# A state-space and feed-forward block on eight cores: the second tile's first norm on a transposed copy of its input

### What does this kernel compute?

```python
# x: [16, 512, 256]; A: [256]; B, W: [256, 256]; b: [256]
def attn(x):                       # a linear state-space layer
    u = einsum('bld,nd->bln', x, B)
    h = scan over l of h[l] = A * h[l-1] + u[l]
    return einsum('bln,on->blo', h, W) + b

def ffn(x):                        # ternary weights in float32, one scale for each output
    h = silu(tlin(x, w1_w, w1_s)) * tlin(x, w2_w, w2_s)     # 256 -> 1024
    h = gelu(tlin(h, h1_w, h1_s))                           # 1024 -> 1024
    h = gelu(tlin(h, h2_w, h2_s))                           # 1024 -> 1024
    return tlin(h, w3_w, w3_s)                              # 1024 -> 256

x = x + layernorm(attn(layernorm(x)))     # layernorm: over the 256 features, no weights
x = x + layernorm(ffn(layernorm(x)))
```

### What was edited?

The second tile's input comes from the host a second time, transposed (`xt`), and is loaded into `xT` (512 KB, by SyncE, behind the input of t1). GpSimd packs mean and reciprocal deviation of t1's 512 tokens into `norm_pair`, stores them to DRAM (`norm_rows`, 4 KB) and loads them back into all 128 partitions (`spread`, 512 KB, in the place of `normed`). VectorE then subtracts and multiplies on `xT` itself (`ln1_turned`), behind the split of mix 4. The old norm, the 8 transposes and the two copies by ScalarE for t1 are gone. Statistics of t1 are computed as before.

```diff
         block = ctx.enter_context(nc.Block())
+        norm_rows = nc.dram_tensor("norm_rows", [P, 2, J], F32, kind="Internal").ap()
+        spread = normed[:, :, :].rearrange("p j d -> p (j d)")
+        by_token = spread.rearrange("p (q a j) -> p a j q", j=J, a=2)
+        xt_blocks = xT[:, :, :].rearrange("p k (j q) -> p k j q", j=J)
...
         @block.sync
+            def load_xt(t):
+                sp.wait_ge(drive_done, KD * half_no(t0_of(t), 1))
+                sp.dma_start(xT[:, :, :], xt).then_inc(xt_loaded, 16)
...
                     for j in range(J):
                         load_x(t1, j)
+                    load_xt(t1)
                     for n in range(PIECES_H1, PIECES):
                         load_w(n)
...
         @block.gpsimd
+            def pair_norm(t):
+                pool.wait_ge(rstd_done[0], block_no(t, J - 1))
+                pool.tensor_copy(norm_pair[:, 0, :], mean_var[:, 0, :, 0]).then_inc(norm_pair_made, 1)
+                pool.tensor_copy(norm_pair[:, 1, :], rstd[:, 0, :]).then_inc(norm_pair_made, 1)
+
+            def spread_norm(t):
+                pool.wait_ge(norm_pair_made, 2 * (t.exact + 1))
+                pool.dma_start(norm_rows, norm_pair[:, :, :]).then_inc(norm_rows_stored, 16)
+                pool.wait_ge(norm_rows_stored, 16 * (t.exact + 1))
+                pool.wait_ge(turn2_done, half_no(Tile(t.exact, 0), 1))
+                pool.dma_start(spread, norm_rows.rearrange("p a j -> (p a j)").partition_broadcast(P)) \
+                    .then_inc(norm_spread, 16)
...
                 for kind in range(3):
                     for j in range(J):
                         rstd_of(kind, t1, j)
+                    if kind == 0:
+                        pair_norm(t1)
+                        spread_norm(t1)
...
         @block.tensor
                     for h in range(2):
-                        if n == TURN1:
+                        if n == DRIVE:
 
                             pe.wait_ge(gelu_done, mix_no(t0, HEAD_MIXES - 1))
-                            turn(t1, h, turn1_done, ln1_out)
-                        if n == DRIVE:
                             for c in range(KD):
                                 drive(t1, h, c)
...
         @block.scalar
-                        if n == TURN1:
-                            turn1_copy(t1, h)
...
         @block.vector
                 def ln1(t, j):
-                    if t.par:
-
-                        dve.wait_ge(turn2_done, half_no(t0, j * 2 // J))
                     normalise(0, t, j, normed, x_io[t.par]).then_inc(ln1_out, 1)
+
+                def ln1_turned():
+                    dve.wait_ge(xt_loaded, 16 * (exact + 1))
+                    dve.wait_ge(norm_spread, 16 * (exact + 1))
+                    for k in range(KD):
+                        dve.tensor_tensor(xt_blocks[:, k], xt_blocks[:, k], by_token[:, 0],
+                                          ALU.subtract).then_inc(xt_centred, 1)
+                    dve.wait_ge(xt_centred, KD * (exact + 1))
+                    for h in range(2):
+                        for k in range(KD):
+                            js = slice(h * J // 2, (h + 1) * J // 2)
+                            mult = dve.tensor_tensor(xt_blocks[:, k, js], xt_blocks[:, k, js], by_token[:, 1, js],
+                                                     ALU.mult)
+                        mult.then_inc(xT_ready, 1)
...
                         if i == STATS1:
                             ln1_stats(t1, j)
-                        if i == LN1:
-                            ln1(t1, j)
...
                 for n in range(MIXES):
                     gelu_split(t0, n)
+                    if n == TURN1:
+                        ln1_turned()
                     if not exact and n in MIX_CHECKS[0]:
                         check_w(MIX_CHECKS[0][n])
```

More of the change, by code:

```diff
@@ L29, in __init__, with ssm_ffn_kernel @@
         self.n = 2 * exact + par
-def ssm_ffn_kernel(nc, x, bw, a_cols, w_all, s_cols, rows, out):
+def ssm_ffn_kernel(nc, x, xt, bw, a_cols, w_all, s_cols, rows, out):
     NT, L, D = x.shape
@@ L113, in ssm_ffn_kernel @@
         y_shift = sb("y_shift", [P, 2, J])
+        norm_pair = sb("norm_pair", [P, 2, J])
         table_seed = sb("table_seed", [P, 1])
@@ L148, in ssm_ffn_kernel @@
         turn1_done = sem("turn1_done")
+        xt_loaded = sem("xt_loaded")
+        norm_rows_stored = sem("norm_rows_stored")
+        norm_spread = sem("norm_spread")
+        norm_pair_made = sem("norm_pair_made")
+        xt_centred = sem("xt_centred")
         xT_ready = sem("xT_ready")
@@ L192, in half_no, with first_no, ln1_no @@
             return 2 * t.n + h + 1
+        def first_no(t, h):
+            return 2 * t.exact + h + 1
         def block_no(t, j):
             return J * t.n + j + 1
+        def ln1_no(t, j):
+            return J * t.exact + j + 1
         def up_no(t, i):
@@ L230, in mix_bank @@
             return side[n] if t.par == 0 and n < HEAD_MIXES else ffn[n % 4]
-        STATS1, LN1 = 13, 14
+        STATS1 = 13
         TURN1, DRIVE, SCAN, READOUT, Y, MID, LN2, TURN2, SETTLE = 4, 5, 5, 6, 6, 7, 8, 10, 11
@@ L254, in _, with t0_of @@
         def _(sp):
+            def t0_of(t):
+                return Tile(t.exact, 0)
             def load_x(t, j):
@@ L291, in one_pass @@
                         load_x(t1, j)
+                    load_xt(t1)
                     for n in range(PIECES_H1, PIECES):
                         load_w(n)
+                if exact:
+                    load_xt(t1)
                 for t in (t0, t1):
@@ L363, in product, with turn @@
                     return pe.matmul(bank, w, lo(op)[:, k, cols], start=False, stop=stop)
-                def turn(t, h, done, ready):
+                def turn(t, h, done, ready, no):
                     for n, j in enumerate(blocks_of(h)):
-                        pe.wait_ge(ready, block_no(t, j))
+                        pe.wait_ge(ready, no(t, j))
                         for k in range(KD):
@@ L478, in one_pass @@
                     pe.wait_ge(ident_made, 3)
-                turn(t0, 0, turn1_done, ln1_out)
+                turn(t0, 0, turn1_done, ln1_out, ln1_no)
                 if not exact:
@@ L487, in one_pass @@
                 bias(1)
-                turn(t0, 1, turn1_done, ln1_out)
+                turn(t0, 1, turn1_done, ln1_out, ln1_no)
                 if not exact:
@@ L497, in one_pass @@
                 keep_warm(WARM[1])
-                turn(t0, 0, turn2_done, ln2_out)
+                turn(t0, 0, turn2_done, ln2_out, block_no)
                 readout(t0, 2)
@@ L504, in one_pass @@
                     if i == SECOND_HALF:
-                        turn(t0, 1, turn2_done, ln2_out)
+                        turn(t0, 1, turn2_done, ln2_out, block_no)
                     up(t0, i)
@@ L526, in one_pass @@
                         if n == TURN2:
-                            turn(t1, h, turn2_done, ln2_out)
+                            turn(t1, h, turn2_done, ln2_out, block_no)
                 if not exact:
@@ L566, in turn1_copy @@
                 def turn1_copy(t, h):
-                    act.wait_ge(turn1_done, half_no(t, h))
+                    act.wait_ge(turn1_done, first_no(t, h))
                     act.activation(xT[:, :, half_cols(h)], attn[h][:, :].rearrange("p (k n) -> p k n", k=KD),
@@ L943 @@
     }
-    in_maps = [{"x_dram": x[c * per_core:(c + 1) * per_core], **shared} for c in range(CORES)]
+    xt = np.ascontiguousarray(x.transpose(0, 2, 1).reshape(B, D // P, P, -1).transpose(0, 2, 1, 3))
+    in_maps = [{"x_dram": x[c * per_core:(c + 1) * per_core], "xt_dram": xt[c * per_core + 1], **shared}
+               for c in range(CORES)]
     nc = bacc.Bacc("TRN2", target_bir_lowering=False, num_devices=CORES)
```

### Where does the old version spend its time?

The page is one execution under the profiler, slowest core; times in us unless marked ns, Lnnn a source line. Parts: engine busy times, 40 slices in busy tenths (PEclk is TensorE's granted clock), DMA queues, the critical chain, the costliest instruction groups (busy, mean ns, idle before and its releaser), DMA issues.

```text
span 191.4 us, 2646 instructions; the slowest of 8 cores (189.5 to 191.4 us)
## 1 busy us (share of the span) xinstructions
PE 181.3 (95%) x966; PEld 103.3 (54%) x966; DVE 128.5 (67%) x317; ACT 57.2 (30%) x104; POOL 21.5 (11%) x47
## 2 busy tenths in 40 slices
PE   7799999999999999999999999999999999999950
PEld 7476877654457654454445555544444444444830
DVE  2549799995599477957996454548889642242791
ACT  3110369235531102133229444621121211322100
POOL 2414320040000042300000000011100000000130
PEclk9789999999999999999999999999999999999997
DMA  5898999999300000000000000000000000000011
GB/s 135 169 260 170 332 304 319 316 324 350 128 0 3 0 0 2 0 3 0 0 0 0 0 3 0 0 0 30 29 29 27 0 0 3 0 0 0 0 60 63
DMA packets 6211, 14.65 MB, mean 77 GB/s; under 512 B 945, under 2 KB 2994, under 8 KB 6194
## 3 DMA queue, kind: packets, MB, share of 16 engines
q1 hardware_dynamic: 6194, 14.44, 25.3%
HBM read 13.39 MB, written 1.05 MB: 75 GB/s over the span
## 4 chain that ended last, share of the span: by engine, by line
PE 87%; DVE 7%; DMA 2%; issue 1%; POOL 0%; ACT 0%; SPq 0%; DVEq 0%
PE ffn L362 31%; PE ffn L363 31%; DVE stats L664 2%; PE attn L378 2%; PE attn L370 2%; PE down L464 2%; PE down L463 2%; PE attn L362 2%; PE down L363 2%; PE attn L363 2%; PE down L362 2%; DMA x_io<-x_dram 2%; PE down L378 2%; PE ffn L390 2%; PE attn L463 1%; PE attn L464 1%
## 5 line engine op out<-in xcount | busy, mean ns | idle before, releaser
L363 PE MATMUL ffn<-h_op,w_f 128*128 128x512 f16 x224 | 84.9, 379 | 0.0
L362 PE MATMUL ffn<-h_op,w_f 128*128 128x512 f16 x224 | 84.9, 379 | 0.0
L610 ACT ACTIVATE full<-ffn,mix_scale 128x512 f32<-128x512 f32 x28 | 19.3, 689 | 80.1 <-PE ffn L363 80.1
L775 DVE TENSOR_SCALAR h_op<-full 128x512 f16<-128x512 f32 x32 | 13.6, 424 | 35.3 <-ACT full L610 35.0
L326 POOL TENSOR_TENSOR rstd<-mean_var,minus_half 128x1 f32<-128x1 f32 x32 | 18.7, 585 | 163.9 <-DVE mean_var L667 163.8
L363 PEld LDWEIGHTS ffn<-h_op,w_f 128*128 128x128 bf16 x224 | 21.9, 98 | 26.1
L362 PEld LDWEIGHTS ffn<-h_op,w_f 128*128 128x128 bf16 x224 | 21.9, 98 | 25.9
L682 DVE SCALAR_TENSOR_TENSOR h_op<-full,h_op 128x512 f16<-128x512 f32 (+1 forms) x56 | 34.3, 612 | 1.3
L363 PE MATMUL ffn<-x_op,w_f 128*128 128x256 f16 (+1 forms) x96 | 26.4, 308 | 0.0
L362 PE MATMUL ffn<-x_op,w_f 128*128 128x256 f16 (+1 forms) x96 | 26.4, 308 | 0.0
L660 DVE TENSOR_REDUCE bad<-w_f 128x1 f32<-128x2048 uint16 x11 | 25.1, 2281 | 0.0
(11 more groups left out here) (83 smaller groups left out, 160.8 us busy)
## 6 DMA issues: line engine op xcount, KB each, us to landing
w_f<-w_dram SPq DMA_DIRECT2D x22, 512.0 KB, 15.5
x_io<-x_dram SPq DMA_DIRECT2D x8, 128.0 KB, 10.0
out_dram<-x_io SPq DMA_DIRECT2D x8, 128.0 KB, 1.9
bw_sb<-bw_dram SPq DMA_DIRECT2D x2, 256.0 KB, 4.0
rows_sb<-rows_dram SPq DMA_DIRECT2D x1, 256.0 KB, 13.3
b_row<-rows_dram SPq DMA_DIRECT2D x1, 1.0 KB
a_sb<-a_dram SPq DMA_DIRECT2D x1, 1.0 KB, 4.5
s_sb<-s_dram SPq DMA_DIRECT2D x1, 16.0 KB, 4.2
```

What stands on the lines that cost most here:

```text
L362: pe.matmul(bank, w, hi(op)[:, k, cols], start=start, stop=False)
L363: return pe.matmul(bank, w, lo(op)[:, k, cols], start=False, stop=stop)
L610: act.activation(full[n % UNIT_BUFS][:, :], mix_bank(t, n)[:, :], ACT.Gelu, scale=mix_scale[:, layer, c:c + 1]).then_inc(gelu_done, 1)
L775: dve.tensor_scalar(hi(op)[part], full[n % UNIT_BUFS][:, :], 2.0 ** power, None, ALU.mult).then_inc(g_hi, 1)
```

### How long did it take before?

| | before |
|---|---|
| time, median of 3 runs | 193.24 us (192.98 to 193.99) |
| time of the profiled execution | 193.7 us |
| its span on the slowest core | 191.4 us (cores: 189.5 to 191.4) |
| TensorE (PE) busy | 181.3 us, 95% |
| VectorE (DVE) busy | 128.5 us, 67% |
| ScalarE (ACT) busy | 57.2 us, 30% |
| GpSimd (POOL) busy | 21.5 us, 11% |
| PE busy in 20 to 40, 40 to 100, 100 to 180 us | 19.67, 60.00, 80.00 us |
| share of TensorE in the chain that ended last | 87% |

### What was expected?

The prediction took TensorE, busy without a gap from 20 to 180 us, to bound the kernel. Its sum was 193.24 - 0.87 + 2.3 + 0.1 = 194.8 us, range 193.6 to 196.8.

### Did it help?

The edit cost 2.5% of the run time.

| | before | with the change |
|---|---|---|
| time, median of 4 runs | 193.62 us (192.98 to 195.66) | 198.84 us (197.71 to 199.56) |
| ratio | | 1.0246, 95% interval 1.0154 to 1.0338 |
| profiled execution | 193.7 us | 199.56 us |
| its span on the slowest core | 191.4 us | 197.6 us (cores: 192.6 to 197.6) |
| start of mix 4 to start of mix 6, by core | 11.23 to 11.24 us | 14.10 to 16.88 us |

The kernel became slower, by 5.2 us between the medians (4.8 us by the ratio, 3.0 to 6.5 by its interval), outside the predicted range. The ratios leave out executions in which the cores of one die ran longer at a lower granted clock; the medians take all. From the page of the kernel after: the span, PE's busy tenths and granted clock in 40 slices of 4.9 us, and the transfers (KB each, median us from issue to landing).

A forecast was written before the change was run, and what follows sets the result against it.

The forecast's parts named there:

- 0.87 us for the eight transposes: On TensorE, the second tile's first norm: removing its eight pipelined transposes saves 54.53 - 53.66 = 0.87 us.
- ScalarE's copies and the old norm: On ScalarE and VectorE: the copies and the old norm's 1.37 us fall away, but neither holds TensorE.
- a weight check: On VectorE after the split of mix 4: the check starts at 57.40 us, and only then comes the new norm.
- the one wait that it named: On TensorE before the drive products: idle from 57.1 to about 59.4 us, until the first half of xT is there.
- the second half of the norm: On VectorE: follows 0.7 us later, inside the first half's 1.7 us of drive products, and costs nothing.
- 2.3 us and 0.1 for semaphores: At the drive products: TensorE idle for 59.4 - 57.1 = 2.3 us, plus 0.1 us for semaphores.
- 0.65 us for 512 columns and 0.36 for 256: On VectorE, first half of xT: two subtractions and two multiplications, 2 x 0.65 + 2 x 0.36 = 2.0 us.
- 14.2 us: Store and spread of 512 KB: time from the statistics' end at 43.2 us until needed at 57.4; expected in time.
- Its bad case: Spread waits 15.5 us like a queued weight piece, lands at 58.7 and adds 1.3 us: 196.1 us.
- The way out that it named: First tile's last hidden blocks and following mixes start earlier if VectorE paces them: 194.8 - 1.4 = 193.4 us.

### Why was the prediction wrong?

Predicted were 194.8 us, with a range of 193.6 to 196.8; measured were 198.84 us. The direction was right, and the price, 1.6 us, was less than a third of the 5.2 us measured.

- **What the change saves.** The prediction took 0.87 us for the eight transposes, by the distance of the starts around them and not by their durations, and gave ScalarE's copies and the old norm no value. That agrees with what was seen: with nearly all of the new arithmetic left out, the kernel took 193.53 us against 193.47, with TensorE waiting 0.9 us; 0.87 us saved, against 1.08 us by which the drive products started late and 0.07 us by which they took longer (3.53 against 3.46), gives 0.28 us, and the stretch from mix 4 to mix 6 grew by 0.29 (11.52 against 11.23 us).
- **Where the cost would lie.** It said that the norm would stand behind a weight check and the split of mix 4 on VectorE, and that TensorE would wait at the drive products. It did, on all eight cores, at the one wait that it named. That the second half of the norm would cost nothing held as well: TensorE went from the first half's products to the second's without a wait.
- **How long that wait would be: mis-sized.** The prediction had 2.3 us and 0.1 for semaphores; the trace shows 3.52 us idle, 3.68 us from start to start. The failing number is the length of the new VectorE operations. It took 0.65 us for 512 columns and 0.36 for 256, from operations that read their operands with unit stride. The new ones read mean and deviation in steps of 8 values, 32 bytes, and took 1.03 and 0.55 us. Read with unit stride, and all else equal, they took 0.65 and 0.36 us each, and TensorE's idle time was 2.35 us, 2.51 from start to start: the estimate holds for the stride that it was taken from. The Trainium skill, in "SBUF — State Buffer", section "Door 1: The DMA port swizzle", says that SBUF has lines of 16 bytes and that an access which crosses to a new line each time pays a penalty, so that float32 can be strided freely only up to 4 values. A step of 8 is beyond that, and the measured factor is 2.07 / 1.29 = 1.6.
- **What follows on the wait: missing.** The sum took an idle microsecond to cost a microsecond. With TensorE idle for 3.5 us the granted clock fell from 1.00 to 0.50 on six of the eight cores, the 16 drive records took 5.2 us on four of these cores, where they had taken 3.46, and the stretch from mix 4 to mix 6 came to 15.8 us on these four and 16.88 us on the worst. With 14 idle products put into the gap no core lost clock, the stretch was 14.1 us on every core, and the time 195.64 us instead of 198.84. The Trainium skill, in "TensorE: Matmul & The Clock Gate", section "What's actually happening", says that the lowered clock is the resting state and that the activity of TensorE releases it, with 1.2 and 2.4 GHz as the two levels, and that what watches it runs freely beside the kernel. The traces agree with the two levels; that the same idle time, to 0.01 us, made six cores fall and left two alone fits a watcher that runs freely, but no run here shows the watcher itself.
- **Which of the two took the time out of the range.** With the whole wait but the clock kept, by the filler products, the time was 195.64 us, inside the predicted 193.6 to 196.8. With unit stride, so a wait as long as predicted, the one run took 194.98 us, also inside, although three cores still lost clock. The measured 198.84 us took both.
- **The time of the slowest core.** The metric is a maximum over eight cores. When six of eight fall, the slowest has nearly always fallen, so the whole loss shows in the time.
- **The transfers.** The prediction gave them 14.2 us and expected them in time. They were: VectorE never waited for them, and the spread took 4.4 to 6.1 us. The margin is smaller than that sounds: with the weight check ahead of the norm moved to a later place, so that the norm could start earlier, six cores waited 0.3 to 1.1 us for the spread. Its bad case, a spread that takes 15.5 us from 43.2 us on, also left out the store that comes first, which took 4.5 to 6.6 us.
- **The way out that it named.** Starting the first tile's last blocks earlier, by the old norm's 1.37 us on VectorE, would have made up for the wait. It did not happen: mix 4 starts at 48.3 to 49.9 us on seven cores and at 51.8 on one, against 48.0 to 50.2 us before.

The main cause of the outcome: on a VectorE that is already behind, the four operations of the turned norm that the first half of `xT` needs take about 3.2 us (of 4.2 for all six) and hold TensorE for 3.68 us, 1.17 of which come from their reading in steps of 32 bytes; the idle time then halves its clock on most cores, which costs up to 2.8 us more. On the core that lost most in this stretch the sum is -0.87 + 3.68 + 2.83 = 5.64 us, which is 16.88 - 11.24; the medians differ by 5.2 us.

The 2.83 us in that sum are the drive products' 65.18 - 58.89 = 6.29 us on core 2 less the 3.46 us of before. On a core that kept its clock they took 3.53 us, so about 0.07 of it is not the clock. Not settled is what decides which core falls: with 2.35 to 2.46 us of idle time three of eight fell; with the weight check ahead of the norm moved away, the core with 2.32 us fell and those with 1.80 (two), 2.15, 2.57 (two), 2.85 and 2.94 us did not.

### What carries over to other kernels?

Work taken off a saturated engine is worth the distance of the starts around it, and work put on its supplier costs the whole delay of the hand-over: before moving anything to another engine, look up when that engine is free at that point, not how busy it is on average. A gap in a dense stream of matmuls costs more than its own length, since the clock may fall behind it; filler products in the gap bought back 3.2 us here. And take the length of a new VectorE operation from one with the same strides.

### What did the hardware show?

- A float32 tensor-tensor operation with one operand in steps of 32 bytes: 1.03 us for 512 columns and 0.55 us for 256; with unit stride 0.65 and 0.36 us (starts apart).
- The granted clock fell to 0.50 after 2.35 us without matmuls on 3 of 8 cores, after 3.5 us on 6 of 8, on one of eight where it was 1.80 to 2.94 us (the one with 2.32), and on none with 0.9 us or with the gap filled. It can fall within the gap or behind it: on core 2 of the changed kernel, where the last matmul ended at 55.37 us and the next started at 58.89, the stretch from 57 to 58 us already has 0.82 and the next 0.50; on core 1, where products resumed at 62.43, the stretch from 62 to 63 us still has 0.98 and the next 0.50.
- A store of 4 KB from GpSimd took 4.5 us to land on the slowest core and 5.8 to 6.6 us on the other seven, while the weights streamed.
- A core can lose more than a microsecond to the clock at the start too: 0.54 and 0.60 of it from 8 to 16 us on core 1 of the changed kernel's profiled execution, before any changed instruction, and 0.62 from 8 to 12 us on core 5 of the kernel before. On the first of these no single wait of TensorE between its first matmul and the fall was longer than 0.35 us, so one long gap is not the only way to it; the cause at the start was not tested.
